# A Mamba-2 block with a gated expert block on eight cores: normalisation split over two engines, issue orders redone

## The edit

The means are subtracted (into xr, OWN first) before the power is read, after which VectorE multiplies the PRE half by its factor and ScalarE the OWN half. The exponential of A_log moves from ScalarE's start to after its first tap of "bc". The warm-up matmuls ahead of the first transposes go from 13 to 12. The orders of VectorE, ScalarE, GpSimd and TensorE and the order and banks of the PSUM fills are redone; no other computation is added or taken away.

```diff
--- before.py
+++ after.py
@@ -30,7 +30,7 @@
 NBLK = FFALL // BLK
 GUB, MIB = 2 * KH * BLK, 2 * KH * 512
 
-WARM = (13, 2)
+WARM = (12, 2)
 RING = 5
 
 FT = -(-FFALL // P)
@@ -59,16 +59,16 @@
 CONV_AT = {u: sum(CONV_STEPS[w] for w in X_ORDER[:n]) for n, u in enumerate(X_ORDER)}
 
 FILL_ORDER = (
-    [(("xr", 0), 0), (("xr", 1), 1), ("dt", 2), (("x", 0), 0), (("x", 1), 1), (("x", "bc"), 2), (("x", 2), 3),
-     ("cum", 4), (("x", 3), 5), (("g", 1), 6), (("up", 1), 7), (("z", 0), 4), (("z", 1), 0), (("x", 4), 3),
-     (("g", 0), 7), (("up", 0), 0), (("xt", 0, PRE), 7), (("xt", 0, OWN), 2), (("x", 5), 4), (("xt", 1, PRE), 2),
-     (("xt", 1, OWN), 7), ("eye", 5), (("ht", 0), 0), (("z", 2), 1), (("x", 6), 2), ("sb", 7), (("x", 7), 0),
-     (("cy", 0), 7), (("g", 3), 4), (("up", 3), 3), (("cy", 1), 7), (("y", 0), 1), (("g", 2), 2), (("up", 2), 6),
-     (("xt", 2, PRE), 1), (("xt", 2, OWN), 0), (("z", 3), 4), (("y", 1), 2), (("xt", 3, PRE), 1),
-     (("xt", 3, OWN), 7), (("cy", 2), 0), ("op", 2), (("g", 4), 0), (("up", 4), 6), (("cy", 3), 0), (("y", 2), 7),
-     (("ht", 1), 1), (("y", 3), 0), (("ht", 3), 1), (("ht", 2), 0), ("down", 6), ("ssq", 1), (("x1t", 0), 2),
-     (("x1t", 1), 1), (("mg", 0), 1), (("mu", 0), 2), (("mg", 1), 0), (("mht", 0), 1), (("mht", 1), 7),
-     (("mu", 1), 4), (("mdown", 0), 6), (("mdown", 1), 1), (("mht", 2), 7), (("mht", 3), 7)])
+    [(("xr", 0), 0), (("xr", 1), 1), ("dt", 2), (("x", 0), 1), (("x", 1), 2), (("x", "bc"), 0), (("x", 2), 3),
+     (("x", 3), 4), (("x", 4), 5), ("cum", 6), (("g", 1), 1), (("up", 1), 7), (("z", 1), 6), (("xt", 0, PRE), 3),
+     (("xt", 0, OWN), 2), (("z", 0), 4), (("x", 5), 3), (("xt", 1, PRE), 0), (("xt", 1, OWN), 2), (("g", 0), 1),
+     (("up", 0), 6), ("eye", 2), ("sb", 0), (("z", 2), 5), (("g", 3), 1), (("up", 3), 7), (("x", 6), 5),
+     (("ht", 0), 4), (("cy", 0), 6), (("x", 7), 0), (("cy", 1), 1), (("y", 0), 6), (("g", 2), 5), (("up", 2), 3),
+     (("y", 1), 5), (("xt", 2, PRE), 0), (("xt", 2, OWN), 4), (("z", 3), 6), (("cy", 2), 4), (("xt", 3, PRE), 5),
+     (("xt", 3, OWN), 3), (("g", 4), 0), (("up", 4), 1), (("ht", 1), 6), (("y", 2), 5), ("op", 3), (("cy", 3), 5),
+     (("y", 3), 4), ("down", 0), ("ssq", 1), (("x1t", 0), 3), (("x1t", 1), 1), (("ht", 3), 6), (("ht", 2), 4),
+     (("mg", 0), 7), (("mu", 0), 1), (("mg", 1), 6), (("mht", 0), 7), (("mu", 1), 3), (("mht", 1), 7),
+     (("mht", 2), 7), (("mdown", 0), 4), (("mdown", 1), 6), (("mht", 3), 7)])
 FILLS = {key: (bank, sum(b == bank for _, b in FILL_ORDER[:n])) for n, (key, bank) in enumerate(FILL_ORDER)}
 assert len(FILLS) == len(FILL_ORDER)
 
@@ -204,7 +204,7 @@
         high_wx = {u: sem(f"high_wx{u}") for u in SPLIT_UNITS}
         split_wx = {u: sem(f"split_wx{u}") for u in SPLIT_UNITS}
         stored = sem("stored")
-        names = ("power_ready", "ones_ready", "stats_step", "var_ready", "rstd_ready", "normed",
+        names = ("power_ready", "ones_ready", "stats_step", "var_ready", "rstd_ready", "centred", "normed0", "normed1",
                  "xr_placed", "v_ready", "ratio_ready", "xn_ready", "w_own_ready", "xr_high", "xr_low", "first_zeroed", "exp_a_ready", "neg_ready", "e_ready", "u_ready", "ln_ready",
                  "c_step", "dt_ready", "da_ready", "decay_t_ready", "w_dt_ready", "route_step", "comb_ready",
                  "tap_ready", "conv_step", "last_tap_ready", "xs_ready", "bc_ready", "sb_ready", "scanned", "m_ready",
@@ -425,11 +425,13 @@
                     made(dve.bn_aggr(mean_var[:, i, :], stats[:, i, :]), "stats_step")
                 reached(dve, "stats_step", 4)
                 made(dve.tensor_scalar(var4[:, 0:2], mean_var[:, :, 1], 1.0 + EPS, EPS * EPS, ALU.mult, ALU.add), "var_ready")
+                for i in (OWN, PRE):
+                    made(dve.tensor_scalar(xr[:, i, :], x_sb[:, i, :], mean_var[:, i, 0:1], None, ALU.subtract), "centred")
                 made(dve.tensor_scalar(var4[:, 2:3], mean_var[:, OWN, 1:2], EPS, None, ALU.add), "var_ready")
                 made(dve.tensor_scalar(var4[:, 3:4], mean_var[:, OWN, 1:2], 1.0 + EPS, EPS * EPS, ALU.mult, ALU.add), "var_ready")
                 reached(dve, "rstd_ready")
-                for i in (PRE, OWN):
-                    made(dve.tensor_scalar(xr[:, i, :], x_sb[:, i, :], mean_var[:, i, 0:1], rstd4[:, i:i + 1], ALU.subtract, ALU.mult), "normed")
+                reached(dve, "centred", 2)
+                made(dve.tensor_scalar(xr[:, PRE, :], xr[:, PRE, :], rstd4[:, PRE:PRE + 1], None, ALU.mult), "normed0")
 
             def place_xr():
                 pb = await_full(dve, ("xr", 1))
@@ -594,77 +596,77 @@
             own_ratio()
             place_xr()
             bias_dt()
+            sigmoid_sum()
             negate_dt()
+            sigmoid()
+            best()
             add_one()
-            sigmoid_sum()
-            sigmoid()
             rounding()
             correction()
             corrected_log()
-            finish_dt()
-            log_decay()
             tap(0, 1)
             tap(0, 2)
             tap(1, 1)
-            prefix_weight()
             tap(1, 2)
+            finish_dt()
             tap("bc", 1)
-            best()
+            log_decay()
             tap("bc", 2)
             tap(0, 3)
+            tap(2, 1)
+            tap(1, 3)
             best_index()
             best_weight()
-            tap(2, 1)
-            tap(1, 3)
+            prefix_weight()
+            tap(2, 2)
             best_masks()
+            tap(3, 1)
+            tap(3, 2)
+            normalise_own()
+            weigh_x(0)
             both_masks()
-            tap(2, 2)
-            expert_weights()
-            tap(3, 1)
-            expert_hidden(1)
-            tap(3, 2)
             tap("bc", 3)
-            weigh_x(0)
-            expert_hidden(0)
-            normalise_own()
             tap(4, 1)
             tap(4, 2)
             weigh_x(1)
+            expert_weights()
+            tap(5, 1)
+            tap(5, 2)
+            expert_hidden(1)
+            expert_hidden(0)
             scan(0)
             scan(1)
-            tap(5, 1)
-            tap(5, 2)
+            scan(2)
+            scan(3)
             scale_carried(0)
-            scan(2)
             tap(6, 1)
             tap(6, 2)
+            scale_carried(1)
+            gated(0)
             tap(7, 1)
             tap(7, 2)
-            gated(0)
-            scan(3)
-            scale_carried(1)
             scan(4)
             weigh_x(2)
+            expert_hidden(2)
             gated(1)
             scan(5)
-            expert_hidden(2)
             scale_carried(2)
-            expert_hidden(3)
             scan(6)
             weigh_x(3)
             scan(7)
             gated(2)
+            scale_carried(3)
+            expert_hidden(3)
+            gated(3)
             expert_hidden(4)
-            scale_carried(3)
-            gated(3)
             fold_squares()
             variance_g()
+            low_mi(0, 0)
             residual()
-            low_mi(0, 0)
+            low_mi(0, 1)
             place_x1()
-            low_mi(0, 1)
+            variance_1()
             low_mi(1, 0)
-            variance_1()
             low_mi(1, 1)
             mlp_hidden(0)
             mlp_hidden(1)
@@ -741,6 +743,11 @@
                 act.dma_start(x_sb[:, OWN, :], x[OWN]).then_inc(loaded_x[OWN], 16)
                 act.dma_start(pack_b[:], pack_b_in).then_inc(loaded_b, 16)
                 act.preload_act_table_set("natural_log_exp_and_others")
+                reached(act, "rstd_ready")
+                reached(act, "centred")
+                made(act.activation(xr[:, OWN, :], xr[:, OWN, :], ACT.Copy, scale=rstd4[:, OWN:OWN + 1]), "normed1")
+
+            def exponent_a():
                 act.wait_ge(loaded_b, 16)
                 made(act.activation(exp_a, exp_a, ACT.Exp), "exp_a_ready")
 
@@ -823,8 +830,8 @@
 
             begin()
             place_xr()
+            score_exp()
             softplus_exp()
-            score_exp()
             softplus_log()
             high_part_wx(2)
             first_tap(0)
@@ -832,64 +839,65 @@
             first_tap(1)
             high_part_wx(4)
             first_tap("bc")
+            exponent_a()
+            first_tap(2)
+            high_part_wx(5)
+            first_tap(3)
             decays()
-            first_tap(2)
-            gate_silu(1)
-            first_tap(3)
-            high_part_wx(5)
             silu_conv(0)
             silu_conv(1)
+            high_part_wx(6)
+            silu_conv(2)
             silu_z(1)
-            silu_conv(2)
-            high_part_wx(6)
+            gate_silu(1)
+            first_tap(4)
+            silu_conv(3)
+            scale_x(0)
+            first_tap(5)
+            silu_conv("bc")
+            place_eye()
+            place_bc()
+            gate_silu(0)
             high_part_wx(7)
-            gate_silu(0)
             silu_z(0)
-            silu_conv(3)
```

(104 more changed lines are left out.)

## What the kernel has to compute

```python
xn = layernorm(x)                                   # mean and variance of each token
# s: Mamba-2 block on xn
xz = rmsnorm(xn, ln1_w) @ in_proj_w.T               # z (2048), xBC (2176), dt (32)
xc = silu(causal_conv4(xBC) + conv_b)               # x_conv, B, C
dt = softplus(dt_proj + dt_bias);  A = -exp(A_log)
h  = exp(A * dt) * h + dt * x * B                   # scan over tokens, 32 heads
y  = rmsnorm((h @ C + D * x) * silu(z), mnorm_w)
x1 = xn + y @ out_proj_w.T
s  = x1 + (silu(gate) * up) @ mlp_out_w.T           # gate, up = rmsnorm(x1, ln2_w) @ mlp_in_w.T
# g: 8 experts, the best 2 of a sigmoid score for each token, and a shared one
g  = silu(shared(xn) + sum_of_2(w_e * expert_e(xn)))
out = x + s * g
```

## Where the time went without the edit

| what | before |
|---|---|
| median of 3 runs | 86.27 us (86.27 to 88.17) |
| the profiled execution's own time | 86.44 us |
| span of the profiled execution, slowest core | 84.6 us |
| spans of the eight cores | 82.8 to 84.6 us |
| TensorE busy | 78.9 us (93%) |
| VectorE busy | 55.9 us (66%) |
| ScalarE busy | 53.4 us (63%) |
| GpSimd busy | 44.6 us (53%) |
| mean granted clock of TensorE, slowest core | 1.000 |

### One profiled run, no edit

How to read it: one execution, slowest core, us unless ns; L and a number is a source line. 1 busy time by engine, 2 the same in 40 slices (tenths; PEclk the granted TensorE clock), 3 DMA queues, 4 the chain that set the end, 5 groups by cost and what they waited for, 6 DMA issues and landing times.

```text
span 84.6 us, 1562 instructions; the slowest of 8 cores (82.8 to 84.6 us)
## 1 busy us (share of the span) xinstructions
PE 78.9 (93%) x504; PEld 64.4 (76%) x504; DVE 55.9 (66%) x134; ACT 53.4 (63%) x122; POOL 44.6 (53%) x44
## 2 busy tenths in 40 slices
PE   6988996999989999997999999999999999999960
PEld 2336876868976899885777999688788988788950
DVE  0454738379994597696999979978355399542140
ACT  2303369489989969596985992399968094216300
POOL 0078439600067907498977998988990200604200
PEclk9999999999999999999999999999999999999999
DMA  1979999999998999999999998999951000000002
GB/s 37 178 249 315 301 320 343 324 322 357 325 339 343 256 140 211 245 290 415 404 339 320 350 298 303 319 333 368 326 202 50 0 0 0 0 0 0 8 0 66
DMA packets 4408, 19.02 MB, mean 225 GB/s; under 512 B 496, under 2 KB 1456, under 8 KB 3248
## 3 DMA queue, kind: packets, MB, share of 16 engines
q1 hardware_dynamic: 4016, 18.64, 70.5%
q10 hardware_dynamic: 384, 0.28, 1.1%
HBM read 18.75 MB, written 0.16 MB: 224 GB/s over the span
## 4 chain that ended last, share of the span: by engine, by line
PE 53%; DMA 31%; DVE 4%; SPq 2%; issue 2%; POOL 2%; ACT 1%; ACTq 0%; DVEq 0%
DMA m<-decay_rows 13%; DMA wx_sb<-in_wx 10%; PE bank L1061 9%; DMA decay_rows<-decay_t 8%; PE bank L1118 8%; PE bank L1136 7%; PE bank L1099 5%; PE bank L1153 4%; PE bank L1172 4%; PE bank L1089 3%; PE bank L1073 2%; PE bank L1156 2%; PE bank L1050 2%; DVE acc L357 2%; PE bank L1109 2%
## 5 line engine op out<-in xcount | busy, mean ns | idle before, releaser
L357 DVE SCALAR_TENSOR_TENSOR acc<-bank,pack_b,acc 128x255 f32<-128x255 f32 (+2 forms) x36 | 14.9, 472 | 1.6 <-ACT acc L684 1.6
L912 POOL TENSOR_TENSOR acc<-acc,last_tap 128x506 f32<-128x506 f32 x6 | 7.6, 1266 | 11.6 <-DVE acc L357 11.5
L1061 PE MATMUL bank<-wgu_sb,xr 128*128 128x352 f32 x40 | 13.0, 467 | 0.6 <-DVE acc L357 0.6
L917 POOL TENSOR_TENSOR m<-m,s_own 128x512 f32<-128x512 f32 x8 | 10.1, 1277 | 2.0 <-DVE m L373 2.0
L1061 PEld LDWEIGHTS bank<-wgu_sb,xr 128*128 128x128 f32 x40 | 7.3, 190 | 4.2 <-DVE acc L357 0.7
L373 DVE TENSOR_TENSOR_SCAN m<-m,bank 128x512 f32<-128x512 f32 x8 | 9.6, 1208 | 1.3 <-DMA m<-decay_rows 1.3
L684 ACT ACTIVATE acc<-bank,pack_b 128x256 f32<-128x256 f32 x16 | 8.8, 565 | 0.7 <-POOL acc L912 0.7
L906 POOL TENSOR_TENSOR wx_lo<-wx_sb,wx_hi 128x512 fp32r<-128x512 f32 x6 | 7.7, 1283 | 3.0 <-ACT wx_hi L757 2.9
L1118 PE MATMUL bank<-wo_sb,cp 128*128 128x256 f32 x32 | 7.8, 382 | 0.0
L1029 PE MATMUL bank<-xr_hi,wx_hi 128*128 128x256 f32 x24 | 6.8, 305 | 1.1 <-POOL wx_lo L906 0.8
L1050 PE MATMUL bank<-xrT,wz_sb 128*128 128x128 f32 x64 | 7.6, 275 | 0.0
(11 more groups left out here) (143 smaller groups left out, 168.2 us busy)
## 6 DMA issues: line engine op xcount, KB each, us to landing
wgu_sb<-in_wgu SPq DMA_DIRECT2D x5, 704.0 KB, 15.5
wz_sb<-in_wz SPq DMA_DIRECT2D x2, 1024.0 KB, 15.6
m<-decay_rows SPq DMA_DIRECT2D x2, 1024.0 KB, 14.0
wo_sb<-in_wo SPq DMA_DIRECT2D x2, 1024.0 KB, 21.3
mi_sb<-in_mi SPq DMA_DIRECT2D x2, 1024.0 KB, 24.7
wd_sb<-in_wd SPq DMA_DIRECT2D x1, 1792.0 KB, 28.2
wx_sb<-in_wx SPq DMA_DIRECT2D x3, 512.0 KB, 9.1
cp<-decay_rows SPq DMA_DIRECT2D x2, 512.0 KB, 12.5
```

What stands on the lines that cost most here:

```text
L357: ins = dve.scalar_tensor_tensor(a, pb[:, jj * SEQ:jj * SEQ + SEQ - s], conv_w[:, tile, TAPS - 1 - s:TAPS - s], a, ALU.mult, ALU.add)
L912: made(pool.tensor_tensor(place, place, last_tap_place(unit)[:, :, TAPS - 1:SEQ], ALU.add), "last_tap_ready")
L917: made(pool.tensor_tensor(m[:, d, :, :], m[:, d, :, :], s_own[:].unsqueeze(1).to_broadcast([P, 4, P]), ALU.mult), "m_ready")
L1061: ins = pe.matmul(pb[:, 0:BLK], xnT[:, k, :], w[:, gu, k, :], start=(k == 0), stop=(k == KH - 1))
```

## On the chip

Change in run time: +2.2%.

The changed kernel took 89.03 us by the median of 4 runs (88.24 to 92.14), the kernel before 86.27 us (86.03 to 88.17) beside it. In some runs of both a part of the chip ran at a lower clock; the ratio leaves those out and is 1.022, with a 95% interval of 1.016 to 1.028. The change makes the kernel slower by 2.2%, or 1.9 us. I had forecast 86.0 us, a range of 85.2 to 87.5 us, and with a chance of 0.82 a difference within 2%.

The account below looks back on a forecast made before the run. The prediction took TensorE to bound the kernel. From 86.27 us it took off 0.9 us of removed waits and added 0.6 us of new ones, with 0 for the start and none at the end: near 86.0 us, range 85.2 to 87.5.

Parts of the forecast that it names:

- TensorE bounds the kernel, and only its standing still can be won or lost: From 44 to 82 us TensorE is busy 37.74 of 38.00 us; gains can come only from moments it stands still.
- The early start is worth nothing, as the first split matmul waits for its weights from DMA: At the start, first transposes and projections come 0.2 to 0.4 us earlier, but the first split matmul does not.
- So the start is counted as 0: At the start, the early gain becomes a longer wait for the split weights, so it enters the sum as 0.
- One warm-up less costs nothing: Before the first transposes, one warm-up matmul less costs nothing; granted clock was 1.00 throughout the later stretch.
- The reordering wins back 0.9 us of waits: On TensorE, the new orders at best remove waits of 0.6 and 0.3 us for taps on VectorE, 0.9 us together.
- It costs 0.6 us of new waits: Around 20 to 26 us, transposes of x and z blocks wait for VectorE: estimated 0.5 to 1 us, 0.6 in the sum.
- The end has no wait and gets none: At the end, with the experts' down projection used later as a filler, TensorE has no wait and gets none.
- The other side: 2.5 us of new waits and 88.2 us: Early transposes, z block and sixth unit wait for banks, some 2.5 us, giving 88.2 us; slower by over 2%: 0.12.

## Review

### Why the prediction was wrong

The changed kernel was 2.2% slower (1.6 to 2.8%; 2.0% when it was measured again), and two parts of the change did it. The main one by the medians is the reordering: with the old start and all orders changed the kernel took 1.3% more than before (0.5 to 2.2%), about 1.15 us. The other is the new start: with the orders of before, the exponential in a place where it holds up nobody and all 13 warm-ups it took 0.8% more (0.4 to 1.1%), about 0.7 us. The two intervals overlap, so it is likely and not certain that the reordering is the larger part. The sum of the two, 1.8 us, is the 1.9 us of the whole within the intervals. In the profiled executions the last matmul ended 1.5 us later; 0.7 us of that is a later first split matmul, and by as much kernels with the same loads differ from one execution to the next.

- *TensorE bounds the kernel, and only its standing still can be won or lost.* Right in the main for the stage up to its last matmul; beside the waits TensorE's busy time between the first split matmul and the last grew from 67.1 to 67.2 us with the new orders alone and to 67.3 us in the changed kernel. The end of the program also counts, and this argument left it out.
- *The early start is worth nothing, as the first split matmul waits for its weights from DMA.* Right. Transposes began 0.1 us earlier in the mean, less than the 0.2 to 0.4 us that I had put on it, and the first split matmul came 2.1 us after ScalarE had its weights, whatever the start (in one core, at the lower clock, 3.6 us). With the new start and with the old one that was 13.06 and 13.02 us.
- *So the start is counted as 0.* This step failed. The work at the start had a cost at the other end: the output stores took 1.95 us to land with the new start and 1.6 us without it, on all cores, while the last matmul ended at 80.44 and 80.45 us. That is 0.35 us of the 0.7; the rest isn't seen in the profiled executions. Two spare semaphores alone (1.000) and one warm-up less alone (1.001) did not do it. In every core of every kernel with the new start the fetch of an 8 KB packet of instructions began within 0.51 us of the stores' first packet, and the stores' packets took 1.22 us in the mean; in every core without it the fetch began 0.8 us or more after that packet, and they took 0.89 us. The new start adds an instruction to VectorE and one to ScalarE, so the likely reason is that the fetch comes one or two instructions earlier in the program; that was not tested, for instance by an added instruction that does nothing, and which of the new instructions does it stays open, since they were never run apart. The Trainium skill, in DMA: Bandwidth & Descriptors, section Anatomy of one DMA, which is on DMAs that GpSimd issues, puts the fixed cost of a DMA at about 2.0 us and most of it on the receipt from the target memory. These stores are SyncE's; both their values are near that figure, and the difference between them is seen in how long their packets took to go out.
- *One warm-up less costs nothing.* Right by itself (ratio 1.001, 0.999 to 1.003). One profiled execution of the changed kernel had a core at 1.2 GHz for some 3 us; one case says nothing of a cause.
- *The reordering wins back 0.9 us of waits.* Mis-sized. The 0.6 us wait stood in the slowest core of one execution; the other seven had idle time of 0.33 us up to 45 us, and so had all sixteen cores in two more profiled executions with the same orders (0.31 to 0.39 us). What there was to win was 0.3 to 0.4 us, not 0.9. I took one core's row for all cores.
- *It costs 0.6 us of new waits.* Mis-sized too, in the other direction, and with the step above this is what failed in the reordering: counted together as a gain of 0.3 us, it lost about 1.15 us. With the orders alone changed TensorE was idle for 0.62 us up to 45 us and 0.22 us after, 0.84 us in all against 0.33 to 0.40; in the changed kernel it was 0.72 and 0.31 us. These 0.4 to 0.5 us of waits and 0.1 us of busy time are what the traces show of the 1.15 us; the other half of the median is not in the profiled execution, which was the fastest of its four, and stays open. The kinds were as forecast up to 45 us: transposes that wait for ScalarE, and a z block that waits for VectorE's taps.
- *The end has no wait and gets none.* Wrong. The long subtraction for the MLP's low parts now stands ahead of the residual, and runs beside GpSimd's power of the variance. That power took 0.58 us before, with VectorE idle, and 1.49 us now, and x1 came 0.22 us late for its transposes.
- *The other side: 2.5 us of new waits and 88.2 us.* The changed kernel is at 88.2 us by the ratio, but not for that reason, and 86.27 - 0.9 + 2.5 would have been 87.9 us. Waits of the kinds named there came to 0.7 us and not 2.5.

What I had not seen behind the new waits for VectorE and for x1 is that the new orders lay VectorE's operations on GpSimd's. The second mask of the chosen experts, an operation on 8 columns, took 1.31 to 1.33 us instead of 0.22 or 0.23, and the multiplication that weighs the experts 1.08 to 1.16 instead of 0.28, in all 40 cores of the five profiled executions with the new orders, ahead of the taps and of later work; in the 48 cores with the old orders none was slower than 0.23 and 0.28. VectorE's busy time rose from 55.9 to 57.5 us though its work is nearly the same. The Trainium skill says why, in SBUF — State Buffer, section SBUF: two separate sides: VectorE's operations with two SBUF inputs, or in a mode that uses both its ports, and GpSimd's contend for one pair of ports, which is "an exclusive lock, not a bandwidth split". The trace agrees: the mask ended when GpSimd's 1.27 us addition did. By the same section of the Trainium skill the pair goes to the operation that starts first; here the mask's record starts 0.03 us ahead of the addition's, and it was the mask that waited. The mask lost 1.1 us directly ahead of the taps that the z block waits for, and the weighing comes too late for it. That the mask made this block's wait of 0.45 us is read from the order of the trace; a run with the masks moved away was not made. There is a rival: in the changed kernel VectorE also stood for 0.56 us ahead of the same taps, in front of a step that needs a result of ScalarE. With the decays put back early that pause was gone, the mask still took 1.3 us, and the z block still waited 0.4 us, which speaks for the mask.

The hole in the loads, DMA share 0.32 for 4 us behind the later decays, looked worst in the trace and is not shown to be the main cause. With the decays put back early it closed and the kernel still took 1.9% more than before, with 0.5 us of waits of its own making in it. By these numbers the hole has 0.8 us at most, with wide intervals; on TensorE it showed as 0.3 and 0.5 us in two cores of eight, and as 0.9 us in one core when the changed kernel was measured again.

### What to carry to other kernels

Take a wait that can be won from all cores, not from the slowest one of one execution, before it enters a sum. When the order of two engines that share a port changes, look at which short operation lands beside which long one: an operation of 0.2 us in an in-order queue can become 1.3 us and hold up everything written behind it. And price a change in pieces by runs: the part that acts at the start made 0.7 of the 1.8 us, and half of that at the end of the program, where a fetch of instructions fell into the output stores.

### What the runs showed of the hardware

Two stores of 64 KB by the same instructions at the end of the program landed in 1.6 us or 1.95 us each, alike on all eight cores. Their packets took longer (0.99 to 1.77 us against 0.84 to 0.93) in each of the 56 cores in which an 8 KB fetch of instructions began within 0.51 us of the stores' first packet, and not in the 32 in which it began 0.8 us or more behind it; neither semaphores nor the number of warm-ups moved it. A VectorE operation on 8 columns took 0.22 us alone and 1.3 us beside a GpSimd addition of 506 columns. GpSimd's power of one column took 0.58 us beside an idle VectorE and 1.49 us beside a subtraction of 1,024 columns there; a later one, in the same kernels, went the other way with the order, from 1.48 to 0.56 us. The same loads, issued alike, reached ScalarE at 10.9 to 11.7 us in the mean of the cores from one execution to another, a scatter of 0.8 us beside the 1.9 us under study.
